# Top-k attention and a local-attention stream on one core: two groups' scores issued after the second product with v, and the halo copy issued after the turned probabilities

### Which function is being tuned?

```python
# branch A, per batch and head (32 groups), T = 1024, D = 8
scores = q @ k.T * D ** -0.5
vals, idx = top_k(scores, int(0.7 * T))
sparse = full(-10000.0); sparse[idx] = vals
ctx = softmax(sparse) @ v
# branch B, six layers, window 32: each window sees itself and the one before
x = attn_layer(shift_tokens(x), ...) + x
x = ffn_layer(shift_tokens(x), ...) + x
# result
x + branch_A(layernorm(x)) + branch_B(layernorm(x))
```

### What does the change do?

In `PE_PLAN` the entries (SCORES, 0) and (SCORES, 1) move from behind (SUMS, 1) to behind (WITH_V, 1); the masked scores of tiles 1 and 2 and the products with v of tiles 0 and 1 now stand ahead of them. In the stream, ACT's call of `halo(u, d + 1)` moves from behind `squares(u, d + 2, 1)` to behind the copy of the turned probabilities and ahead of `squares(u, d + 3, 0)`. No instruction is added or taken away.

```diff
-        PE_PLAN = ((MASKED, 0), (SUMS, 1), (SCORES, 0), (SCORES, 1), (MASKED, 1), (WITH_V, 0), (MASKED, 2), (WITH_V, 1), (MASKED, 3),
+        PE_PLAN = ((MASKED, 0), (SUMS, 1), (MASKED, 1), (WITH_V, 0), (MASKED, 2), (WITH_V, 1), (SCORES, 0), (SCORES, 1), (MASKED, 3),
                    (WITH_V, 2), (MASKED, 4), (WITH_V, 3), (SCORES, 2), (SUMS, 0), (SCORES, 3), (MASKED, 5), (WITH_V, 4),
...
                         if exists(u, d + 2):
                             squares(u, d + 2, 1)
-                        if exists(u, d + 1):
-                            halo(u, d + 1)
                         if exists(u, d + 3):
                             stage(u, d + 3)
...
                         if exists(u, d):
                             exps(u, d)
                             turned_out(PT_, u, d, lambda c: pt[:, c, :])
+                        if exists(u, d + 1):
+                            halo(u, d + 1)
                         if exists(u, d + 3):
                             squares(u, d + 3, 0)
```

### What does the profiler show before the change?

How to read it: one execution, slowest core, us unless ns; L and a number is a source line. 1 busy time by engine, 2 the same in 40 slices (tenths; PEclk the granted TensorE clock), 3 DMA queues, 4 the chain that set the end, 5 groups by cost and what they waited for, 6 DMA issues and landing times. The chain is left out here.

```text
span 3673.6 us, 109646 instructions
## 1 busy us (share of the span) xinstructions
PE 2771.0 (75%) x41202; PEld 1911.0 (52%) x41203; DVE 2912.4 (79%) x5796; ACT 2978.6 (81%) x5825; POOL 810.5 (22%) x576
## 2 busy tenths in 40 slices
PE   5356666665656656666899999999999999999986
PEld 3144444444444444453666666666666666666654
DVE  5899888889998998876777777777777777777773
ACT  4899999999999999955777777777777777777773
POOL 0000000000000000004434344343434434344340
PEclk7566556666666666568999999999999999999997
DMA  0000000000000000002222222222222222222220
GB/s 23 6 7 7 8 7 7 6 6 8 7 8 8 8 8 7 5 12 81 55 53 74 52 65 62 64 59 51 74 52 65 63 63 60 50 74 52 64 52 31
DMA packets 93508, 134.37 MB, mean 37 GB/s; under 512 B 32512, under 2 KB 34688, under 8 KB 92928
## 3 DMA queue, kind: packets, MB, share of 16 engines
q1 hardware_dynamic: 93312, 131.89, 14.6%
HBM read 20.62 MB, written 1.05 MB: 6 GB/s over the span
## 5 line engine op out<-in xcount | busy, mean ns | idle before, releaser
L423 ACT ACTIVATE junk_act<-scores,points 128x1024 bf16<-128x1024 f32 x512 | 581.0, 1138 | 21.1 <-DVE points L500 21.1
L358 PE MATMUL ps<-k_stack,q_stack 72*128 72x512 bf16 x512 | 229.2, 566 | 420.6 <-DMA k_stack<-k_parts 226.4
L371 PE MATMUL ps<-q_stack,k_stack 72*128 72x128 bf16 x2048 | 406.1, 286 | 177.9 <-ACT exps_t_a L438 174.1
L1506 ACT ACTIVATE exps_b<-ps,less_max,rnorm_q_scaled 128x64 f32<-128x64 f32 x1536 | 465.5, 443 | 6.2 <-DVE less_max L1666 4.7
L1185 POOL TENSOR_TENSOR k_cos<-k_normed,rotary_scaled 128x1024 f32<-128x1024 f32 x96 | 226.5, 2359 | 919.2 <-PE ps L1267 676.3
L373 PE MATMUL ps<-minus_ident,drops 128*128 128x128 bf16 x2048 | 409.4, 288 | 0.0
L371 PEld LDWEIGHTS ps<-q_stack,k_stack 72*128 72x128 bf16 x2048 | 273.5, 135 | 254.3 <-issue 238.9
L1248 PE MATMUL ps<-w_qkv,x_tile 128*128 128x512 f32 x768 | 383.8, 603 | 24.1 <-DMA w_o<-b_wo 16.3
L438 ACT ACTIVATE exps_t_a<-ps 128x512 f32<-128x512 f32 x512 | 282.0, 589 | 94.8 <-PE ps L373 94.8
L657 POOL COPY v_head<-v_a 128x64 f32<-128x64 f32 x32 | 7.6, 238 | 1552.4 <-PE ps L386 1525.4
L470 DVE TENSOR_SCALAR_CACHE_REDUCE scores<-ps 128x1024 f32<-128x1024 f32 x256 | 309.0, 1217 | 36.0 <-PE ps L358 35.7
(11 more groups left out here) (208 smaller groups left out, 6639.7 us busy)
## 6 DMA issues: line engine op xcount, KB each, us to landing
v_windows<-v_tok SPq DMA_DIRECT2D x1536, 64.0 KB
w_qkv<-b_wqkv SPq DMA_DIRECT2D x18, 512.0 KB, 3.6
q_stack<-q_parts SPq DMA_DIRECT2D x288, 16.0 KB
k_stack<-k_parts SPq DMA_DIRECT2D x288, 16.0 KB
w_o<-b_wo SPq DMA_DIRECT2D x6, 512.0 KB, 3.6
w<-b_w SPq DMA_DIRECT2D x6, 341.0 KB, 3.1
w<-b_w SPq DMA_DIRECT2D x6, 192.0 KB, 2.8
x<-x_t SPq DMA_DIRECT2D x1, 1024.0 KB, 5.0
```

The source lines that it names most:

```text
L358: mm = nc.tensor.matmul(ps[:, BANK * (2 * (j % 2) + h):BANK * (2 * (j % 2) + h + 1)], qs[:, n % SLOTS, P * j:P * (j + 1)], ks[:, n % SLOTS ...
L371: nc.tensor.matmul(out, ks[:, n % SLOTS, P * c:P * (c + 1)], qs[:, n % SLOTS, P * j:P * (j + 1)], start=True, stop=False)
L423: nc.scalar.activation(junk_a[:, j % 2, :], S[:, g, j, :], ACT.Sign, bias=at, accum_out=cnt[:, g, k, j:j + 1]).then_inc(s_ct, 1)
L1506: ins = nc.scalar.activation(pe_[:, h, :], ps[:, at:at + 2 * WIN], ACT.Exp, bias=less[:, h:h + 1], scale=rq[:, d % 2, h:h + 1])
```

### How fast was the old version?

| what | value |
|---|---|
| median of three runs | 3671.88 us (3668.37 to 3675.6) |
| the profiled execution | 3675.4 us, its span 3673.6 us |
| busy: PE / PEld / DVE / ACT / POOL | 2771.0 / 1911.0 / 2912.4 / 2978.6 / 810.5 us |
| `L423`, Sign counts against later points | 512 of 1138 ns, 581.0 us busy, idle before 21.1 us |
| `L358`, PE scores | 512 of 566 ns, idle before 420.6 us, 226.4 us of it for the k_stack transfers |
| `L438`, exponentials of the top-k branch | 512 of 589 ns, idle before 94.8 us, for `L373` on PE |
| `L371`, masked scores on PE | 2048 of 286 ns, idle before 177.9 us, 174.1 us for `L438` |
| mean granted TensorE clock | 0.815 of full |

### Did it help?

Run time went down by 1.8%.

The changed kernel took 3606.88 us (median; 3604.44 to 3609.78), beside 3670.12 us for the kernel before in the same comparison: 63.2 us less, a ratio of 0.9824 with a 95% interval of 0.9806 to 0.9841. The profiled executions had spans of 3673.6 us before and 3607.2 us after.

What follows compares the result with a forecast made beforehand. The prediction took ACT to set the pace in the top-k branch, with DVE close behind; 40 us saved there and 5 us in the stream gave 3627 us as the likeliest time, range 3602 to 3658 us.

Steps and rivals of the forecast that it cites:

- the stream's term: In the stream, the 0.50 us halo copy leaves the stretch ahead of the exponentials: 0.1 us in each of 48 pairs, 5 us.
- the top-k part: In the top-k branch, ACT waits less for PE's masked scores: 1.3 us over some 31 periods, 40 us.
- The feared return: DVE's order holds the top-k period; in the stream the halo delays turned q and k 0.2 us in 96 tiles: 3691 us.

### Why was the prediction right, and which term was too small?

The prediction named 3627 us as the likeliest time, 45 us less than the 3671.88 us of the kernel before: 40 us from the top-k branch and 5 us from the stream. Measured are 3606.88 us, 63.2 us less than the kernel before in the same comparison. The top-k branch alone gave 43.9 us, the stream's part alone 20.3 us, so nearly all that was missed lies in the stream's term.

**The main cause.** In the top-k branch PE came to the scores of the group two ahead before their transfers had landed (155.1 us of waiting in 1000 us, none of it left after the change), and the masked scores for which ScalarE, the engine that sets the pace, was waiting stood behind them in PE's order. With PE's new order alone the kernel took 3625.25 us against 3669.12 us, 43.9 us of the 63.2 us that the whole change gave. That the late transfers are the cause, not the place of the scores, is shown by a kernel with the old order and a fifth slot, so that the transfers may start a period earlier: it took 3629.23 us, with a period of 46.32 us against 47.92 us before and 46.25 us in the changed kernel.

**Direction and mechanism of the top-k part: right.** The prediction took ScalarE's wait for the masked scores, 57.0 us in 1000 us, as the thing to be removed, left 0.9 us a period of it standing, so that 1.8 us could go, and let VectorE's (DVE's) thresholds take some of that back: 1.3 us over 31 periods, 40 us. Measured are 1.67 us over the 29 periods that can be counted, and 43.9 us with PE's new order alone. The waits in the same 1000 us bear out each piece: ScalarE's for masked scores fell from 57.0 to 15.6 us, or from 2.7 to 0.7 us a period, its wait for thresholds rose from 10.5 to 21.3 us, or from 0.5 to 1.0 us a period, and VectorE, which the prediction held to have 1.8 us a period to spare, waits 4.4 us for the counts instead of 37.9 us.

**The stream's term: right in sign, a quarter of its size.** In the stream ScalarE's copy of the last window of keys (the halo copy) left the stretch ahead of the exponentials. The prediction said that the exponentials mostly start on DVE's maxima, so little of the halo copy was on the path, 0.1 us a pair, 5 us. The halo copy moved alone gave 20.3 us, 0.40 us a pair, the whole time that the copy holds ScalarE. The step that failed is the choice of the path. That the exponentials would hardly start earlier was right: they start 4.31 us behind the squares ahead of them before and after. That little was to be gained did not follow from it. In the first tile of a pair the path does not run through the exponentials' start but through the copy of the turned context on ScalarE, which stood behind squares, halo copy, the copies of a coming input tile and a table load without a gap; behind it follow PE's variance, the down and the output projection, DVE's addition to the stream, and by the program only behind that PE may turn the probabilities. The rows for it had been there in the kernel before: PE's variance waited 1.03 us for the turned context, DVE's addition 0.80 us for the output projection, the copy of the turned probabilities 1.01 us for PE. PE began to turn them at 2625.53 us, 0.28 us behind the end of DVE's addition; in the changed kernel it was again 0.28 us behind it, there 0.07 us before the last exponential had ended (the start needs only the first half of the heads). A kernel with PE's new order and the halo copy only just past the turned context, so that the exponentials start no earlier than before, took 3609.53 us, near the 3606.88 us of the whole change and well under the 3625.25 us without a move.

**Only one tile of a pair counted.** A pair is two tiles of 128 tokens. With the halo copy moved in the second tile alone, beside PE's new order, the kernel took 3625.75 us. In that tile ScalarE waited 0.70 us for PE's turned context behind the halo copy before the change and waits 1.07 us after it; the copy only shortened a wait. The prediction had spread the term over pairs without asking which tile has the table load and which the wait.

**The feared return did not come.** The strongest way to the other side was that the halo copy, now ahead of the next squares, would delay the turned q and k by 0.2 us in each tile. In the two tiles of a pair ScalarE idled 0.95 and 0.70 us there for PE, and still idles 0.57 and 0.31 us, so the copy went into idle time.

**Left open.** With the old order in PE, the halo copy placed just past the turned context gave only 9.2 us in the timed runs (ratio 0.9974, 0.9956 to 0.9991), while its profiled execution, with 3650.25 us the second fastest of its ten, showed the full 0.40 us a pair. The interval just meets that of the halo copy moved as in the change with the old order (0.9931 to 0.9962). In this kernel and in the kernel before, the fastest run had the highest mean granted TensorE clock and the slowest the lowest: 3647.56 us at 0.818 and 3672.55 us at 0.811 here, 3657.74 us at 0.819 and 3679.71 us at 0.813 before. Whether the clock hid a part of the gain was not tested; why the timed runs gave less than in the company of the new order is not settled.

### What carries over to other kernels?

When the pacing engine waits for another engine's result, look at what that other engine stood waiting for just before. Here an instruction that was early by far in its own schedule but waited for a transfer blocked all that stood behind it in its engine's order, and moving it back (43.9 us) or giving its buffer one more slot (39.9 us) freed the path about equally. When a copy is moved, follow each instruction behind it in its queue to its own consumers, the side ones too: the gain here ran through a copy for a different stage, which shared the queue, and not through the instruction that looked like the next step. A wait that an engine has right behind a small instruction is a warning that removing the instruction may only lengthen the wait, as in the second tile of each pair. Where no wait follows, the instruction may count in full, as in the first tile; whether it does is decided by the path behind it.

### What did the runs show of the hardware that was not expected?

Issuing is the larger part of a set of small transfers here: 18 transfers of 16 KB took SyncE 0.67 us each, 12 us in all, and PE went on 2.0 us behind the start of the last issue. The Trainium skill, "DMA: Bandwidth & Descriptors", section "Anatomy of one DMA — SWDGE (gpsimd) path", gives about 2.0 us as the fixed cost of a transfer, for GpSimd's path; the 2.0 us on SyncE's path here are the same size. Whether two issuing engines would halve the 12 us was not tried.

PE's granted clock in the top-k branch fell although PE had more to do in the same time. The stretch from 600 to 1000 us before and after: busy us (and instructions) of PE, PEld, DVE, ACT and POOL, then the granted clock of PE, the DMA share and GB/s:

```profile
600.00:1000.00 400.00, 242.56 (x2436) 174.19 (x2436) 361.76 (x731) 373.65 (x622) 1.90 (x8) 0.62 0.04 7
```

```profile
600.00:1000.00 400.00, 260.57 (x2523) 185.87 (x2521) 374.96 (x759) 384.73 (x638) 2.13 (x9) 0.57 0.04 8
```

The clock moves between its levels of 1.2 and 2.4 GHz, and its mean went from 0.62 to 0.57 of full, with 2523 matmuls instead of 2436; over the whole branch the matmuls of the products with v took 388 ns instead of 374 ns. What this cost was not isolated; PE waits for ScalarE's exponentials in 201.3 us of the 1000 us from 500 to 1500 us, so it had time to spare. In the stream both kernels have 1.00.

Some 4 us of the difference between the two profiled spans belong to neither part of the change. At the end of the stream PE's output projection ran at another granted clock, 0.70 of full in the stretch from 3617 to 3633 us before, 1.00 from 3554 to 3566 us after:

```profile
3623.87 3.36 PE L1342 MATMUL ps<-ctx_bt,w_o 128*128 128x128 f32 x16
```

```profile
3559.84 1.95 PE L1342 MATMUL ps<-ctx_bt,w_o 128*128 128x128 f32 x16
```

The kernel before has 20.66 us there, from its third last to its second last table load (3618.93 to 3639.59 us), the changed kernel 16.63 us (3556.63 to 3573.26 us). With the new order alone it is 16.64 us (3574.04 to 3590.68 us), and with a fifth slot and neither part of the change 17.34 us (3576.27 to 3593.61 us), so the long end does not go with the old orders. Each of these is one execution; how often the kernel before has the long end is not known.
